# Row scatters in pairs between shared FFN tiles, twelve of sixteen shared tiles ahead of the experts

### What does this kernel compute?

```python
x = x + attn(layernorm(x), ...)            # linear attention, out @ wo.T + bo
x = x + xattn(layernorm(x), ctx, ctx, ...) # softmax attention with ALiBi
xf = layernorm(x)                          # 2048 x 256
probs = softmax(xf @ gate_w.T)             # 8 experts
weights, indices = top_k(probs, 2); weights /= weights.sum()
h = silu(xf @ w_gate[e]) * (xf @ w_up[e])  # 176 wide, for each expert e
out = sum over the token's two e: weight * (h @ w_down[e])
sh = silu(xf @ shw_gate) * (xf @ shw_up) @ shw_down   # 352 wide
x = x + out + sigmoid(xf @ shgate_w) * sh
```

### What does the change do?

- `EARLY_SHARED` is 12: shared tiles 8 to 11 move from behind the experts to ahead of them, on all engines.
- POOL: `rstd3(13)` goes ahead of `send(0)`, `send(1)` behind `rstd3(14)`, and from `send(2)` on each send waits for a semaphore of the shared tiles: `send(2)` for tile 1's `s_hl_ready`, `send(t)` up to t = 12 for tile t - 1's `s_h_ready`, `send(13)` to `send(15)` for `e_h_ready` of the first three expert slots.
- `transpose_sh(1)` on PE and `sh_high(1)` on ACT go one place ahead, `route_weights(0)` and `score_max(15)` on DVE too.
- The tail's combines: none among the shared tiles; all 8 in a row when the last low part is made, ahead of the last two `residual3`.
- `WARM_UP` is 5, and the dummies of the pass t = -1 are 2 and not 6.

```diff
-EARLY_SHARED = 8
+EARLY_SHARED = 12
-WARM_UP = 7
+WARM_UP = 5
@@ POOL
+            rstd3(TILES - 3)
             send(0, 0)
-            rstd3(TILES - 3)
-            send(1, 0)
             subtract_max(TILES - 1)
             rstd3(TILES - 2)
-            for t in range(2, 6):
-                send(t, 0)
+            send(1, 0)
+            pool.wait_ge(sm["s_hl_ready"], 2)
+            send(2, 0)
             rstd3(TILES - 1)
             for b, (t0, n) in enumerate(BATCHES):
-                for t in range(max(t0, 6), t0 + n):
+                for t in range(max(t0, 3), min(t0 + n, EARLY_SHARED + 1)):
+                    pool.wait_ge(sm["s_h_ready"], t)
                     send(t, b)
+            for t in range(EARLY_SHARED + 1, TILES):
+                pool.wait_ge(sm["e_h_ready"], t - EARLY_SHARED)
+                send(t, 1)
@@ PE
-                fill_warm(t, 2)
-                if has(t, 1) and not has(t, 0):
-                    fill_warm(t, 4)
+                if has(t, 0):
+                    fill_warm(t, 2)
+                elif has(t, 1):
+                    fill_warm(t, 2)
             transpose_x3(14)
+            transpose_sh(1, 1, A2)
             probs_values(15, 1)
-            transpose_sh(1, 1, A2)
@@ ACT
+            sh_high(1, 1, A2)
             copy_xn3T(14)
-            sh_high(1, 1, A2)
@@ DVE
+            route_weights(0)
             v.wait_ge(sm["sg4_ready"], 1)
             shared_h(0, 0, A2, A1)
-            route_weights(0)
             scale_values(14)
             score_add(15)
+            score_max(15)
             sh_low(0, 0, A2)
-            score_max(15)
             slot_table(1)
+            for t in range(8, EARLY_SHARED):
+                shared(t)
-            combined = {12: 1, 13: 3, 14: 5, 15: 7}
+            combined = {17: 7}
```

### Where does the old version spend its time?

The page is one execution under the profiler, slowest core; times in us unless marked ns, Lnnn a source line. Parts: engine busy times, 40 slices in busy tenths (PEclk is TensorE's granted clock), DMA queues, the critical chain, the costliest instruction groups (busy, mean ns, idle before and its releaser), DMA issues.

```text
span 409.5 us, 11888 instructions
## 1 busy us (share of the span) xinstructions
PE 361.4 (88%) x3870; PEld 311.2 (76%) x3870; DVE 277.0 (68%) x904; ACT 209.5 (51%) x546; POOL 227.5 (56%) x263
## 2 busy tenths in 40 slices
PE   8889999999999999999895476862998999999995
PEld 5666777877887877877785476852998999998984
DVE  2657887777787777786884236681665776664696
ACT  2235666766767666767553313310465666664331
POOL 1247677787676887766847706274143444444280
PEclk9999999999999999999996959895999999999999
DMA  7912102122101111010001201321463444431663
GB/s 218 371 65 57 57 4 59 57 57 59 27 30 55 55 55 55 18 38 16 1 3 53 81 26 65 88 97 65 120 182 107 131 120 129 123 102 52 238 265 129
DMA packets 22013, 36.15 MB, mean 88 GB/s; under 512 B 2928, under 2 KB 15856, under 8 KB 21968
## 3 DMA queue, kind: packets, MB, share of 16 engines
q1 hardware_dynamic: 18128, 25.59, 20.5%
q0 software_dynamic: 3408, 9.39, 6.3%
q10 hardware_dynamic: 432, 0.59, 0.4%
HBM read 22.88 MB, written 12.69 MB: 87 GB/s over the span
## 4 chain that ended last, share of the span: by engine, by line
PE 67%; issue 9%; DVE 9%; ACT 9%; another core or an unknown queue 3%; POOL 1%; ACTq 0%; DVEq 0%; POOLq 0%
PE ps L828 25%; PE ps L597 7%; PE ps L726 4%; PE ps L644 4%; PE ps L698 3%; PE ps L673 3%; PE ps L606 3%; PE ps L663 2%; PE ps L631 2%; PE ps L762 2%; PE ps L967 2%; PE ps L952 2%; ACT w_hi L1084 2%; ACT q L1040 2%
## 5 line engine op out<-in xcount | busy, mean ns | idle before, releaser
L564 POOL DMA_INDIRECT y_rows<-e_y,out_row x39 | 37.4, 959 | 59.8 <-ACT e_y L1259 58.5
L514 POOL DMA_INDIRECT xs_rows<-x_send,pos x32 | 31.2, 974 | 21.8 <-issue 21.8
L497 POOL TENSOR_TENSOR w_lo<-w_stage,w_hi 128x852 f32 (+1 forms) x14 | 28.0, 1997 | 20.9 <-ACT w_hi L1084 19.8
L483 POOL TENSOR_TENSOR bias_t<-alibi,key_off 128x1024 f32<-128x1024 f32 x16 | 37.8, 2361 | 0.0
L828 PE MATMUL ps<-w_hi,s_hh 128*128 128x256 f32 (+1 forms) x48 | 16.2, 338 | 19.2 <-issue 8.9
L490 POOL TENSOR_TENSOR sc<-sc,smax 128x1024 f32<-128x1024 f32 x16 | 30.4, 1903 | 4.1 <-DVE smax L1402 3.6
L597 PE MATMUL ps<-wkv,xn1T 128*128 128x512 f32 x64 | 31.7, 618 | 0.5 <-ACT xn1T L1076 0.5
L1736 DVE SCALAR_TENSOR_TENSOR e_gg<-e_th,ps 128x176 f32<-128x176 f32 x39 | 13.2, 337 | 25.3 <-ACT e_th L1248 22.7
L828 PE MATMUL ps<-w_hi,s_xh 128*128 128x352 f32 x64 | 23.2, 363 | 7.2 <-issue 4.7
L828 PE MATMUL ps<-w_hi,xh 128*128 x78 | 27.2, 348 | 2.1 <-issue 1.6
L456 POOL TENSOR_TENSOR st<-mv,eps 128x1 f32<-128x1 f32 x32 | 6.9, 217 | 36.7 <-DVE mv L1385 24.0
(11 more groups left out here) (223 smaller groups left out, 1183.3 us busy)
## 6 DMA issues: line engine op xcount, KB each, us to landing
w_stage<-in_w_ffn_dram SPq DMA_DIRECT2D x14, 426.0 KB, 3.4
xs<-xs_rows SPq DMA_DIRECT2D x39, 130.5 KB
yg<-y_rows SPq DMA_DIRECT2D x8, 512.0 KB, 7.9
ctxT<-in_ctxT_dram SPq DMA_DIRECT2D x16, 128.0 KB, 2.1
out_dram<-x_all SPq DMA_DIRECT2D x7, 256.0 KB, 2.6
x_all<-in_x_dram SPq DMA_DIRECT2D x1, 1280.0 KB, 11.8
xs_rows<-zeros SPq DMA_DIRECT2D x9, 130.5 KB, 8.1
y_rows<-e_y,out_row POOLq DMA_INDIRECT x39
```

Source lines behind the costliest of these rows:

```text
L483: nc.gpsimd.tensor_tensor(bias_t[:, :].rearrange("p (h k) -> p h k", h=HEADS), alibi[:, :].rearrange("p (h k) -> p h k", h=HEADS), ko, ALU ...
L497: nc.gpsimd.tensor_tensor(w_lo[:, cols], w_stage[:, half, :], w_hi[:, cols].bitcast(F32), ALU.subtract).then_inc(sm["w_lo_ready"], 1)
L514: nc.gpsimd.indirect_dma_start(out=xs_d[:, :], out_offset=bass.IndirectOffsetOnAxis(ap=pos[:, t, r:r + 1], axis=0), in_=x_send[:, t, :], i ...
L564: nc.gpsimd.indirect_dma_start(out=y_d[:, :], out_offset=bass.IndirectOffsetOnAxis(ap=out_row[:, i:i + 1], axis=0), in_=e_y[:, q, :], in_o ...
```

### How long did it take before?

| | |
|---|---|
| Median of three timed runs | 409.42 us (408.54 to 413.59) |
| Profiled execution, its own time | 411.32 us |
| its span, first to last instruction | 409.5 us |
| mean clock granted to PE | 0.961 of full speed |
| PE busy | 361.4 us, 88% of the span |
| PEld / DVE / POOL / ACT busy | 311.2 / 277.0 / 227.5 / 209.5 us |
| Row scatters (L514) | 32 of 974 ns on average, 31.2 us |
| Result scatters (L564) | 39 of 959 ns, 37.4 us |
| DMA | 36.15 MB, mean 88 GB/s |

### Faster or slower?

Run time went down by 2.7%.

| | before | after |
|---|---|---|
| Median of four timed runs | 409.62 us (408.54 to 413.59) | 400.04 us (398.38 to 400.96) |
| Profiled execution, its own time | 411.32 us | 398.38 us |
| its span / mean granted clock | 409.5 us / 0.961 | 396.6 us / 0.981 |

The change makes the kernel faster: the ratio of after to before is 0.973, 95% interval 0.9688 to 0.9772, or 9.6 us between the medians. I predicted 393.5 with a range of 386 to 402; the median is inside the range and 6.5 us above the value, and 2 us outside the 387 to 398 that I had given my own forecast: it lies in the part of the range that I had kept for rival A. One caution for all that follows: the profiled execution of before lies 1.7 us above the median of these four runs, that of after is the shortest of its four and lies 1.7 under. The two traces differ by 12.9 us, the medians by 9.6.

What follows compares the result with a forecast made beforehand. It took PE as the bound, busy nearly throughout attention and experts but idle about 26.3 us in four drain stops. Terms 0.75 + 13.1 - 2.5 + 5.8 = 17.2 us saved gave 393.5 us, range 386 to 402.

Steps and rivals of the forecast that it cites:

- rival A: At the first expert slots: burst of sends costs 10.7 us, not 2.5, with "remote" waits as sign: 401.7; chance 0.13.
- b, c and d: Three PE stops in the drain (7.4, 4.0, 10.7 us), blamed on long bursts of row scatters on POOL.
- rival D: In the drain's shared tiles each pair also holds back PE's news, 1.7 us each: 416.5 to 418, slower; chance 0.06.
- The spacing of tiles 4 to 11: Drain: seven intervals from tile to tile, five of 4.5 us and two of 3.55, 29.6 us together.
- The start: Head of the kernel: fewer dummy passes on PE save 0.75 us, bounds 0 and 1.1.
- stall a: Drain, PE idle 215.10 to 219.30 because send(0) is ahead of rstd3(13) on POOL; the whole 4.2 us go.
- a pair alone does not do it: Drain: two scatters with a gap behind them do not hold back news of PE's results; a long burst does.
- 0.8 and 0.6: Behind stall a: 0.8 us from PE's clock, 0.6 from shared tile 1's transposes moved ahead of probs_values(15).
- the sends among the experts: First three expert slots: sends 13 to 15, six scatters nearly back to back, lose 2.5 us.
- Tail: End of the kernel: sums and combines in lockstep, 1.72 us a pair, end 403.7 instead of 409.5, gaining 5.8 us.
- by sums and combines and not PE: Sign of a right forecast: at the tail's end sums and combines set the time, not PE.
- rival C: Tail: sum and combine strictly in turn, 1.96 us a pair, gaining 4.1 instead of 5.8: 395.2; chance 0.10.

Runs made afterwards that it cites:

- e1: Changed kernel without the waits that pace the sends, so send(2) to send(15) wait for their data alone: 420.6 us, ratio 1.026 to the kernel before.
- e2: Kernel before with one edit, rstd3(13) ahead of send(0) on POOL: 406.54 us, ratio 0.9897.
- e12: e8 with its sends packed, three scatters in some shared tiles, leaving one scatter for the experts: 400.79 us, ratio 0.975 to the kernel before.
- e8: Changed kernel with send(0) behind subtract_max(15), send(3) and later sends one tile earlier, and the tail order of e4: 395.94 us, ratio 0.9609 to the kernel before.
- e7: Changed kernel with EARLY_SHARED 10, two shared tiles back behind the experts, ten scatters among the experts: 406.89 us, ratio 0.9915 to the kernel before.
- e11: Kernel before with the attention stage's hardware loop two tiles shorter, same work and order: 412.43 us, ratio 1.0022.
- e4: Changed kernel with DVE's tail reordered: residual3(14) ahead of the combines, residual3(15) behind the seventh, last combine last: 399.05 us, ratio 0.9706 to the kernel before.
- e3: Changed kernel with send(14) moved behind the second result scatter and send(15) behind the fifth: 402.14 us, ratio 0.9795 to the kernel before.
- e6: Changed kernel with send(3) to send(8) released two at a time, four scatters in every second shared tile: 401.48 us, ratio 0.9775 to the kernel before.
- e9: Changed kernel with the attention stage's hardware loop two tiles shorter, same work and order: 401.83 us, ratio 0.9788 to the kernel before.
- e10: Changed kernel with the attention stage's hardware loop four tiles shorter, same work and order: 399.72 us, ratio 0.9739 to the kernel before.

### Why was the prediction right, and where its steps were wrong?

**Right: what b, c and d were.** Pairs one tile apart took all three away, and the stretch behind runs at full clock. e1 shows it: with the same twelve tiles and no pacing the stops come back. A pair inside a tile, as forecast, delays nothing. POOL's pair under the products of tile 8 and ACT's next step:

```profile
256.00 0.96 POOL L514 DMA_INDIRECT xs_rows<-x_send,pos  x1 [1.71 <-DVE s_h L1657]
257.26 0.96 POOL L514 DMA_INDIRECT xs_rows<-x_send,pos  x1 [0.30 <-issue]
```

```profile
257.39 0.46 ACT L1189 ACTIVATE s_th<-ps 128x352 f32<-128x352 f32 x1 [1.86 <-PE ps L833]
```

ACT wakes for PE's products while the second scatter runs, and in all of tiles 4 to 11 it starts `s_hh` 0.04 us behind the end of PE's transposes. So rival D, 1.7 us for each pair, falls for the pairs in tiles. The spacing of tiles 4 to 11 was sized well: 28.28 us for seven intervals (239.69 to 267.97), 29.6 predicted. The start was too: 0.93 us, 0.75 predicted. (D's limit was added up wrongly: 24 us in place of 2.5 give 415, not yet the 417.6 that lies its own 8.2 us above before.)

**Wrong: stall a, and "a pair alone does not do it".** The step took all 4.2 us of a, and 0.8 and 0.6 beside it. In after PE stands again, by these rows of PE, ACT, DVE and POOL:

```profile
213.88 0.27 PE L879 MATMUL ps<-ident,s_h 128*96 128x128 f32 x1
217.23 0.48 PE L738 MATMUL ps<-ident,xn 128*128 128x128 f32 x2 [3.08 <-DVE sc L1401]
```

```profile
215.91 0.38 ACT L1194 ACTIVATE s_hh<-ps 128x256 fp32r<-128x256 f32 x1 [2.68 <-remote]
```

```profile
215.86 1.22 DVE L1401 TENSOR_TENSOR sc<-ps,bias_t 128x1024 f32<-128x1024 f32 x1 [2.06 <-remote]
```

```profile
212.90 1.18 POOL L514 DMA_INDIRECT xs_rows<-x_send,pos  x1 [0.80 <-issue]
214.39 0.96 POOL L514 DMA_INDIRECT xs_rows<-x_send,pos  x1 [0.30 <-issue]
```

PE ends its transposes at 214.15, the last work it has for now; ACT wakes for them at 215.91, 0.56 us behind the end of the pair (215.35), and DVE for the scores at 215.86. A pair did here what I had said only a long row does. The rows I had argued from, a pair of before at 219.26 beside a prompt ACT, were true but one case. At tile 0's down product after is 2.3 us ahead (222.86 to 220.56), 1.4 of it beyond the start, where I had about 5. The moved `rstd3(13)` gives 4.5 there by itself (e2, 13.4 to 8.8); `route_weights(0)`, moved ahead on DVE in the same change, released `send(0)` so early that its pair fell onto PE's last results. Its last step in after, where e2 has the weights at 214.65:

```profile
211.67 0.18 DVE L1506 TENSOR_TENSOR x_send<-tops,x_send 128x10 f32<-128x10 f32 x1
```

That is the step to blame: I followed what the moved `rstd3(13)` starts earlier, and not what the moved `route_weights(0)` starts earlier. The lead at tile 4 is 12.9, with 16.45 predicted.

**Half right: the sends among the experts.** The mechanism was named, and "remote" waits came in the first slots, my sign of A. The size depends on where one stops: 2.5 predicted, 4.8 measured from slot 1 to slot 8, under the half of rival A's 10.7, and 3.1 over the whole stage (84.4 us against 81.3). POOL and ACT there:

```profile
283.12 0.96 POOL L514 DMA_INDIRECT xs_rows<-x_send,pos  x1 [0.30 <-issue]
286.31 0.96 POOL L568 DMA_INDIRECT y_rows<-e_y,out_row  x1 [2.23 <-ACT e_y L1264]
```

```profile
280.52 0.32 ACT L1253 ACTIVATE e_th<-ps 128x176 f32<-128x176 f32 x1 [2.08 <-remote]
282.01 0.38 ACT L1258 ACTIVATE e_hh<-ps 88x256 fp32r<-88x256 f32 x1 [1.17 <-remote]
```

ACT's two late wakes hold it idle for 3.25 us; the row loads of later slots give a smaller part (PE waits 0.89 us for `xs` at 292.84). The experiments give the size roughly, by the length of the stage: with none or one of these scatters left for the experts it takes 81.2 and 81.5 us (e1, e12), with four 84.0 (e8), with six 83.7 to 86.2, with ten 91.4 (e7). Four and six are not set apart.

**Not foreseen: +1.8 at slot 11.** In before, slot 11 came 2 us late (311.13, 3.9 behind slot 10); in after it has its usual 2.1. In before PE waits 0.73 us there for the slot's rows and 0.55 for DVE. I had counted the experts behind slot 8 as equal. In e11, whose experts are those of before, the late slot lies ahead of slot 8 instead (slots 1 to 8 take 17.26 us, where before takes 15.35), so this entry and the one above are best read as one loss of 3.0.

**Tail: 4.7 instead of 5.8.** The sums and combines ran somewhat faster than I took; what I overlooked is the two `residual3` behind them. The last down product on PE needs the product buffer that `residual3(14)` empties, and that stands behind all combines on DVE:

```profile
383.63 7.35 DVE L1815 TENSOR_TENSOR x_all<-yg,x_all 128x512 f32<-128x512 f32 x5 [1.15 <-POOL yg L577]
391.01 0.42 DVE L1669 TENSOR_TENSOR x_all<-ps,x_all 128x256 f32<-128x256 f32 x1
393.95 0.42 DVE L1669 TENSOR_TENSOR x_all<-ps,x_all 128x256 f32<-128x256 f32 x1 [2.51 <-PE ps L833]
```

PE's nine matmuls in between take 2.27 us at the low clock, and DVE idles 2.51. That the tail's end is set "by sums and combines and not PE" was wrong by this one product. e4 shows that the loss is smaller than these 2.9 us, since the stores were next.

Of sum and combine the tile `yg` shows (min, median, max in ns, first and last start):

```profile
L577 POOL TENSOR_TENSOR yg<-yg x8: 1256/1496/2922, 376.1 to 388.1; 128x512 f32<-128x512 f32 x8
L1815 DVE TENSOR_TENSOR x_all<-yg,x_all x8: 677/1208/1748, 380.6 to 390.3; 128x512 f32<-128x512 f32 x8
```

The last four combines start 1.67 us apart (385.29 to 390.30), so the pace of 1.72 that I took was near, and rival C's pace of 1.96 did not come. Turns there were all the same. The longest sum, 2.92 us from 380.67 on, ran beside three combines that took no longer than alone:

```profile
380.59 1.88 DVE L1815 TENSOR_TENSOR x_all<-yg,x_all 128x512 f32<-128x512 f32 x3
```

It was lengthened by 1.64 of the 1.81 us in which they ran beside it. By the exclusive lock that the Trainium skill states for such a pair (page "SBUF — State Buffer", section "SBUF: two separate sides"), whichever of the two starts first holds the other up; the trace agrees in this place. What was wrong in C is the price: it adds the two lone durations (1.26 and 0.68 here), and a pair took 1.67.

**The sum.** Predicted 17.2 us on the profiled run, measured 12.9: -3.5 in stall a and what follows to tile 4 (with the start), +0.9 between tile 4 and slot 1, -2.3 in the first slots, +1.8 at slot 11, -1.1 in the tail. The other 3.3 us between 12.9 and the medians' 9.6 lie in which execution was profiled. In the kernels that share after's program up to there (e1, e3, e4, e6, e7) tile 1's products start at 222.3 to 223.2, against 221.96 in after's own trace: a usual run loses about another 1 us at the first pair, as far as these five traces tell. The place of the median inside the range is in part luck: the range held because its upper end was kept for rival A, which did not come.

**What stays open.** Why ACT and DVE learn late of PE's results while scatters run, the runs do not show. They do not tell whether POOL's issuing or the transfer of the rows does it, for in every row both run; nor whether PE's signals are late or PE itself, for the profile models the ends of matmuls. Two of after's signals, for work that ended at 213.67 and 214.15, came at 215.84 and 215.89, 0.05 us apart, which looks more like signals held back together. Open is also why one pair delays them (after, e9, e10) and another row does not, such as e2's at 215.59, in whose middle ACT wakes promptly at 217.16. Many late wakes lie at the end of a row or up to 2.4 us behind it, but two of e1 (246.93 and 272.03) lie in the middle of theirs, and so do these two of before, which my reading that each lies at the end of a burst had passed over:

```profile
256.74 0.38 ACT L1179 ACTIVATE s_xh<-ps 128x256 fp32r<-128x256 f32 x1 [1.39 <-remote]
273.96 0.39 ACT L1243 ACTIVATE xh<-ps 128x256 fp32r<-128x256 f32 x1 [3.27 <-remote]
```

So the end of the row is not a rule either. Established is only that the late wakes come with the rows, that pacing removes those of b, c and d, and that the loading of instructions is not behind the two stops where it was tried.

### What carries over to other kernels?

In this kernel row scatters issued by one engine's program held up engines that have nothing to do with them, mostly in waits for which the trace names no releaser. Where that happens, give each pair a place of its own, released by the event behind which a long run of products starts, and treat the number of such places as a budget (here about a pair per tile: fours and triples ran together, and what is left over costs 0.4 to 1.0 us a scatter, by 2.4 to 4.9 us for six and 10.0 for ten, among work that has scatters of its own). When a change moves several steps ahead, follow for each what it releases, and ask what the released work then lies on: here one of two moves took back most of what the other gave. Read leads as a table from place to place; a lead of 12.9 us at one place is no gain until the next bottleneck has been passed.
